# Query and key of a unit in one instruction, root rounds of four units, a ring of eight, layers written out

## What was changed

1. ScalarE's square and copy, VectorE's rotated product and sums of squares, and GpSimd's three passes take q and k of a unit in one instruction of 1024 columns instead of two of 512. The banks of q and k are released together.
2. A round of 14 root steps covers four units (66 columns) instead of two (33); its steps are spread over two iterations, seven in each. The lags grow to match, and the buffer of q and k has eight slots instead of four. GpSimd's product with the cosines works in place in that buffer, so the buffer t1 goes.
3. The loop over layers, in which several waits compared with a register, is written out, so that all waits are on constants.
4. The feed-forward part is placed anew: the layer-norm's four normalising instructions go from VectorE to ScalarE, the low parts of its result from VectorE to GpSimd, the copy of "a" with its bias on ScalarE goes and is folded into VectorE's product with the gate, and gate and "a" chunks come at other iterations. The projection of v lags by two units. The key buffer is laid out so that only every second tile copies the 32 columns of its neighbour. The split of the next layer's weights starts earlier.

```diff
-M_LAG, T_LAG, P_LAG, O_LAG, WO_LAG = 3, 4, 6, 7, 9
-ROUND = 14
-HEADS_W, ROUND_W = 33, 39
+V_LAG, M_LAG, T_LAG, P_LAG, O_LAG, WO_LAG = 2, 6, 7, 9, 10, 12
+ROUND, GROUP = 14, 4
+HEADS_W, ROUND_W = 66, 72
+RING = 8
...
-            with e.Fori(1, DEPTH) as layer:
-                for b in range(BATCH):
-                    body(layer * BATCH + b, b, layer)
+            for g in range(BODIES):
+                body(g, g % BATCH, g // BATCH)
...
 (TensorE, project)
-                    wait(pe, rotated, 2 * u - 1 + kind)
+                    wait(pe, rotated, u)
...
 (ScalarE)
-            def square(g, n, kind):
-                act.wait_ge(projected, 3 * u + kind + 1)
-                wait(act, reduced, 2 * u + kind - 1)
-                x = ps[:, P_BANK[kind], :]
-                nc.scalar.activation(sq[:, kind, :], x, ACT.Square).then_inc(squared, 1)
-                wait(act, summed, 2 * (u - 2) + kind + 1)
-                nc.scalar.activation(t1[:, slot(n, 0, 2), kind, :], x, ACT.Copy).then_inc(qk_copied, 1)
+            def square(g, n):
+                act.wait_ge(projected, 2 * u + 2)
+                wait(act, reduced, u)
+                x = ps[:, 0:2, :]
+                nc.scalar.activation(sq[:, :, :], x, ACT.Square).then_inc(squared, 1)
+                wait(act, tk, u - RING + 1)
+                nc.scalar.activation(qk[:, slot(n, 0, RING), :, :], x, ACT.Copy).then_inc(qk_copied, 1)
...
+                    if n == LNB_AT and ffn:
+                        act.wait_ge(ln_shift, g - 1)
+                        for t in range(TILES):
+                            m = nc.scalar.activation(xt[:, t, :], xt[:, t, :], ACT.Identity, bias=lnm[:, t:t + 1], scale=rn[:, 0, HEADS_W + t:HEADS_W + t + 1])
+                        m.then_inc(xt_normed, 1)
...
-                    if c is not None:
-                        act.wait_ge(a_done, i * NFC + (c + 1))
-                        nc.scalar.activation(hid[0:rows, c, :], W1B[0:rows, :], ACT.Identity, bias=b1_sb[0:rows, 0, c:c + 1]).then_inc(a_copied, 1)
...
 (VectorE)
+            def rotary(g, n):
+                x = ps[:, 0:2, :].rearrange("p k (h a d) -> p k h a d", a=2, d=DH // 2)[:, :, :, ::-1, :]
+                sin = rot[:, 1::2, t, :].rearrange("p k (o a d) -> p k o a d", o=1, a=2).to_broadcast([128, 2, 8, 2, DH // 2])
+                dve.wait_ge(qk_copied, u + 1)
+                wait(dve, summed, u - 1)
+                nc.vector.tensor_tensor(t2[:, s, :, :].rearrange("p k (h a d) -> p k h a d", a=2, d=DH // 2), x, sin, ALU.mult).then_inc(rotated, 1)
...
-                if n % 2 == 0:
+            def step(g, n, place):
+                if n % GROUP < 2:
+                    k = place + ROUND // 2 * (n % GROUP)
...
+            def a_times_gate(g, n, place):
+                    dve.wait_ge(gelu_done, i + 1)
+                    dve.wait_ge(a_done, i * NFC + c + 1)
+                    nc.vector.scalar_tensor_tensor(gate[0:rows, c, :], W1B[0:rows, :], b1_sb[0:rows, 0, c:c + 1], gate[0:rows, c, :],
+                                                   ALU.add, ALU.mult).then_inc(hid_done, 1)
...
-                        ln_normalise(xt, xt, lnr_bodies, newton, done, xt_normed, g - 2)
-                        nc.vector.tensor_tensor(xn_lo[:, :], xn[:, :], xn_hi[:, :].bitcast(F32), ALU.subtract).then_inc(xnl_ready, 1)
...
 (GpSimd)
+            def turn(g, n):
+                x = qk[:, slot(n, 0, RING), :, :].rearrange("p k (h d) -> p k h d", d=DH)
+                pool.wait_ge(qk_copied, u + 1)
+                nc.gpsimd.tensor_tensor(x, x, cos, ALU.mult).then_inc(cos_done, 1)
+            def add(g, n):
+                pool.wait_ge(cos_done, u + 1)
+                pool.wait_ge(rotated, u + 1)
+                nc.gpsimd.tensor_tensor(x, x, y, ALU.add).then_inc(summed, 1)
+            def mul(g, n):
+                pool.wait_ge(newton, (u // GROUP + 1) * ROUND)
+                pool.wait_ge(summed, u + 1)
+                nc.gpsimd.tensor_tensor(x, x, r, ALU.mult).then_inc(normed, 1)
...
+                    if n == LNB_AT and ffn:
+                        nc.gpsimd.tensor_tensor(xn_lo[:, :], xn, xn_hi[:, :].bitcast(F32), ALU.subtract).then_inc(xnl_ready, 1)
```

More of the change, by code:

```diff
@@ L172, in wait, with bodies @@
         def wait(e, s, value):
-            if not isinstance(value, int) or value > 0:
+            if value > 0:
                 e.wait_ge(s, value)
         def at_most(value, total):
-            return min(value, total) if isinstance(value, int) else value
+            return min(value, total)
         def live(i, total):
-            return not isinstance(i, int) or 0 <= i < total
-        def bodies(e, body):
-            for b in range(BATCH):
-                body(b, b, 0)
-            with e.Fori(1, DEPTH) as layer:
-                for b in range(BATCH):
-                    body(layer * BATCH + b, b, layer)
+            return 0 <= i < total
+        def bodies(body):
+            for g in range(BODIES):
+                body(g, g % BATCH, g // BATCH)
             body(BODIES, 0, None)
@@ L371, in _ @@
                     windows(t, t)
[L372 to L375, removed]
+                for tile in range(4, 16):
+                    windows(tile, tile % 4)
+                for layer in range(1, DEPTH):
                     load_raw(layer)
                     load_scales(layer)
-                    with sp.Fori(-16, 0, 4) as tile:
-                        for t in range(4):
-                            windows(layer * 32 + tile + t, t)
+                    for t in range(-16, 0):
+                        windows(layer * 32 + t, t % 4)
                     for t in range(16):
[L382 to L387, removed]
+                        windows(layer * 32 + t, t % 4)
+                        if t in (1, 3, 7, 8):
+                            {1: load_wo, 3: load_ln, 7: load_b1, 8: load_ff}[t](layer)
+                for tile in range(NTILES - 16, NTILES):
+                    windows(tile, tile % 4)
                 sp.wait_ge(wsplit_lo, DEPTH * 6)
@@ L435, in project @@
             def project(g, b, layer, n, kind):
-                u, h, t = unit(g, n, 0), half(n, 0), tslot(n, 0)
+                lag = V_LAG if kind == 2 else 0
+                u, h, t = unit(g, n, lag), half(n, lag), tslot(n, lag)
                 bank = ps[:, P_BANK[kind], :]
-                if isinstance(b, int) and b == 0 and n < 2:
-                    pe.wait_ge(wsplit_lo, layer * 6 + (3 * n + kind + 1))
                 if kind < 2:
-                    wait(pe, rotated, 2 * u - 1 + kind)
-                else:
+                    if b == 0 and n < 2:
+                        pe.wait_ge(wsplit_lo, layer * 6 + (2 * n + kind + 1))
+                    wait(pe, rotated, u)
+                else:
+                    if u % (UPB * BATCH) < 2:
+                        pe.wait_ge(wsplit_lo, u // (UPB * BATCH) * 6 + 5 + h)
                     wait(pe, v_copied, u)
@@ L509, in ffn_chunk, with feed_forward @@
                 m.then_inc(gate_done if part else a_done, 1)
+            def feed_forward(g, b, layer, n, place):
+                c, i = gate_chunk(g, n, place)
+                if c is not None:
+                    if c == 0:
+                        if b == 2 and layer is not None:
+                            pe.wait_ge(w1_lo_ready, layer + 1)
+                        wait(pe, xnl_ready, i + 1)
+                        wait(pe, res2, i)
+                    wait(pe, gate_copied, i * NFC + c)
+                    wait(pe, res1, res1_until(g, n))
+                    ffn_chunk(1, W1B, c, FROWS[c])
+                c, i = a_chunk(g, n, place)
+                if c is not None:
+                    wait(pe, gate_copied, i * NFC + NFC)
+                    wait(pe, hid_done, i * NFC + c)
+                    wait(pe, res1, res1_until(g, n))
+                    ffn_chunk(0, W1B, c, FROWS[c])
+                if n == 7 and place == 0 and live(g - 3, BODIES):
+                    if b == 3:
+                        pe.wait_ge(ffp_in, (layer + 1) * 64)
+                    wait(pe, hid_done, (g - 2) * NFC)
+                    wait(pe, res1, res1_until(g, n))
+                    for c, rows in enumerate(FROWS):
+                        m = nc.tensor.matmul(W1B, w2_sb[0:rows, c, :], gate[0:rows, c, :], start=c == 0, stop=c == NFC - 1)
+                    m.then_inc(down_done, 1)
             def body(g, b, layer):
@@ L540, in body @@
                         m.then_inc(wo_done, 1)
[L542 to L559, removed]
+                    feed_forward(g, b, layer, n, 0)
                     if live(unit(g, n, P_LAG), NUNITS):
@@ L562, in body @@
                         transposes(g, "p", n, dsub[:, slot(n, P_LAG, 2), :], tp)
-                    if now:
+                    if live(unit(g, n, V_LAG), NUNITS):
                         project(g, b, layer, n, 2)
@@ L581, in body @@
                         attend(g, n)
-            bodies(pe, body)
+            bodies(body)
```

(89 more changed lines are left out.)

325 lines of the change are left out of this document (144 added, 181 removed).

## The program it belongs to

```python
def attn_layer(x, Wqkv, qs, ksc, Wo):
    q, k, v = jnp.split(x @ Wqkv, 3, -1)          # 16 heads of 64
    q, k, v = (sh(q), sh(k), sh(v))
    q = l2norm(q) * qs
    k = l2norm(k) * ksc
    q = q * cos * scale + rotate_half(q) * sin * scale
    k = k * cos * inv + rotate_half(k) * sin * inv
    out = local_attention(q, k, v)                # softmax over the own and the previous window
    return out.transpose(0, 2, 1, 3).reshape(b, n, INNER) @ Wo

def ffn_layer(x, g, bln, W1, b1, W2, b2):
    xn = (x - mu) / jnp.sqrt(var + 1e-05) * g + bln
    a, gate = jnp.split(xn @ W1 + b1, 2, -1)
    return a * jax.nn.gelu(gate, approximate=False) @ W2 + b2

for i in range(DEPTH):                            # DEPTH = 6
    x = attn_layer(shift_tokens(x), ...) + x
    x = ffn_layer(shift_tokens(x), ...) + x
```

## Baseline

| | |
|---|---|
| median of 3 runs | 3964.12 us (3956.28 to 3980.36) |
| the profiled execution's own time | 3960.8 us |
| its span in the profile | 3959.0 us |
| TensorE busy (matmuls) | 3313.0 us, 84% |
| VectorE busy | 3240.9 us, 82% |
| GpSimd busy | 2868.1 us, 72% |
| ScalarE busy | 2690.9 us, 68% |
| chain that ended last, by engine | PE 52%, DVE 23%, issue 13%, ACT 7% |

### Profiler output for the unedited kernel

One profiled execution on the slowest core, in us unless ns is written; L12 is line 12 of the kernel. 1 busy time (PEld: TensorE's weight loads), 2 busy tenths in 40 slices (PEclk: granted clock), 3 DMA queues, 4 the chain that ended last, 5 costly groups with the idle time before them and its releaser, 6 DMA issues.

```text
span 3959.0 us, 167932 instructions
## 1 busy us (share of the span) xinstructions
PE 3313.0 (84%) x64656; PEld 2650.0 (67%) x64656; DVE 3240.9 (82%) x8124; ACT 2690.9 (68%) x5241; POOL 2868.1 (72%) x2504
## 2 busy tenths in 40 slices
PE   3888888888888888888888888888888888888868
PEld 2767667666766677666666666666676667666745
DVE  7788888888887888888888888888887888788856
ACT  3767767776767677766767776677766667766745
POOL 5878777777776777777777877787777777777700
PEclk9999999998998999999899999899999999999979
DMA  2222222222221222222222321222222222222211
GB/s 79 61 57 81 56 55 57 71 54 70 60 62 46 61 57 67 77 56 56 62 56 58 87 54 48 55 72 57 76 57 56 55 62 58 56 56 56 57 30 38
DMA packets 165755, 236.14 MB, mean 60 GB/s; under 512 B 44006, under 2 KB 64996, under 8 KB 164196
## 3 DMA queue, kind: packets, MB, share of 16 engines
q1 hardware_dynamic: 164964, 225.30, 21.9%
HBM read 21.75 MB, written 2.10 MB: 6 GB/s over the span
## 4 chain that ended last, share of the span: by engine, by line
PE 52%; DVE 23%; issue 13%; ACT 7%; POOL 1%; DVEq 1%; SPq 1%; ACTq 0%; DMA 0%; POOLq 0%
PE ps L449 16%; PE ps L456 12%; PE ps L496 5%; PE ps L474 5%; PE ps L539 5%; PE ps L508 5%; DVE xt L869 4%; DVE hid L1041 3%; DVE roots L905 2%; DVE roots L922 2%; DVE t L896 2%; DVE smax L1082 2%; ACT t L681 1%; PE ps L468 1%; ACT L695 1%
## 5 line engine op out<-in xcount | busy, mean ns | idle before, releaser
L1167 POOL TENSOR_TENSOR t<-t,rot 128x512 f32<-128x512 f32 x768 | 991.6, 1291 | 409.7 <-ACT t L681 398.2
L1171 POOL TENSOR_TENSOR qk<-t 128x512 f32<-128x512 f32 x768 | 984.7, 1282 | 301.0 <-issue 180.8
L896 DVE TENSOR_TENSOR t<-ps,rot 128x512 f32<-128x512 f32 x768 | 529.2, 689 | 502.0 <-ACT t L681 498.1
L1182 POOL TENSOR_TENSOR qk<-qk,roots 128x512 f32<-128x512 f32 x768 | 816.0, 1084 | 100.7 <-DVE roots L967 99.8
L679 ACT ACTIVATE sq<-ps 128x512 f32<-128x512 f32 x768 | 456.6, 595 | 475.1 <-PE ps L449 462.2
L449 PE MATMUL ps<-wqkv_hi,xh 128*128 128x512 f32 x1152 | 596.7, 518 | 211.1 <-POOL xl L1159 127.8
L456 PE MATMUL ps<-ident,qk 128*128 128x128 f32 x3072 | 501.3, 289 | 37.9 <-ACT xt L777 29.5
L456 PEld LDWEIGHTS ps<-ident,qk 128*128 128x128 f32 x3072 | 415.4, 151 | 170.7 <-POOL qk L1182 40.4
L905 DVE TENSOR_REDUCE roots<-sq 128x8 f32<-128x512 f32 x768 | 518.9, 676 | 0.0
L449 PE MATMUL ps<-wqkv_lo,xh 128*128 128x512 f32 x1152 | 482.4, 419 | 2.5 <-issue 2.4
L449 PE MATMUL ps<-wqkv_hi,xl 128*128 128x512 f32 x1152 | 481.7, 418 | 0.0
(11 more groups left out here) (118 smaller groups left out, 6498.1 us busy)
## 6 DMA issues: line engine op xcount, KB each, us to landing
vw<-v_sb SPq DMA_DIRECT2D x1152, 128.0 KB
vw<-v_sb SPq DMA_DIRECT2D x768, 64.0 KB, 2.0
wqkv_raw<-L_ffn_Wqkv SPq DMA_DIRECT2D x6, 1536.0 KB, 7.9
t<-L_attn_X SPq DMA_DIRECT2D x16, 256.0 KB, 2.8
wo_sb<-L_ffn_Wo SPq DMA_DIRECT2D x6, 512.0 KB, 4.0
out<-t SPq DMA_DIRECT2D x8, 256.0 KB, 2.3
w_raw<-L_ffn_W SPq DMA_DIRECT2D x6, 341.0 KB, 8.2
w_sb<-L_ffn_W SPq DMA_DIRECT2D x12, 57.0 KB
```

What stands on the lines that cost most here:

```text
L896: nc.vector.tensor_tensor(t2[:, s, kind, :].rearrange("p (h a d) -> p h a d", a=2, d=DH // 2), x, sin, ALU.mult).then_inc(rotated, 1)
L1167: nc.gpsimd.tensor_tensor(x, x, cos, ALU.mult).then_inc(cos_done, 1)
L1171: nc.gpsimd.tensor_tensor(qk[:, slot(n, 0, 4), kind, :], t1[:, s, kind, :], t2[:, s, kind, :], ALU.add).then_inc(summed, 1)
L1182: nc.gpsimd.tensor_tensor(x, x, r, ALU.mult).then_inc(normed, 1)
```

## A guess before measuring

Bodies alternate between a TensorE-only stretch and one through VectorE; TensorE's idle 10.3 us in each of 48 bodies makes 494 us winnable. Three quarters gives 3964 - 370, about 3590 us, range 3430 to 3770 us.

## On the chip

The edit cost 0.53% of the run time.

The changed kernel takes 3984.39 us (median of 18 runs) against 3962.9 us of the kernel before in the same series: 1.0053 times as long, 95% interval 1.0035 to 1.0071. No change by more than 1%, but clearly not the gain that was forecast. The profiled execution took 3994.08 us, its span is 3992.3 us.

A forecast was written before the change was run, and what follows sets the result against it.

The forecast's parts named there:

- the one for the layer norm that the prediction had read: In one body's chain of waits, TensorE waits for VectorE's four layer-norm instructions, 3.84 us.
- some 600 us of steps become about 390 us: VectorE's root steps: half the rounds of 14 go, with a reduce estimated at 290 ns at double width.
- the doubled reduce: VectorE's reduce in the root steps: 220 ns over 66 columns, estimated 290 ns at double width.
- the rival: Wide GpSimd and VectorE passes slow each other down: 10 us per unit on GpSimd, 4200 us; slower by over 1%: 0.07.
- The 370 us outside the bodies: Time outside the 48 bodies, taken as 3964 - 48 x 74.9 us and used in the 4200 us case.
- 120 us in all: VectorE's passes over q and k: joining saves fixed parts of passes of 689 and 676 ns; 1.22 us a pair.
- the loop from q's projection to VectorE's rotated product: Two projections, two ScalarE passes, one VectorE pass: about 5.7 us against TensorE's 7.6 us per unit; stalls in heavy units.
- three quarters of the 494 us: TensorE's idle time in the bodies: 10.3 us winnable in each of 48, of which 370 us was expected.
- roughly 550 us: Work taken off VectorE by fewer root rounds, joined q and k, and layer-norm instructions and low parts moved away.
- the four layer-norm instructions and the low parts: VectorE work that leaves that engine: 171.4 us for the layer-norm instructions and 62.2 us for the low parts.

## Afterwards

### Why the prediction was wrong

The prediction forecast 3590 us, a tenth faster, and the kernel came out at 3984 us against 3963 us.

**The main cause, as measured.** The change did remove waits of TensorE, among them the one for the layer norm that the prediction had read, about 412 us in all, but it brought about 486 us of new ones. Two parts of it were isolated and account for 168 us of the 394 us between the forecast and the measured time: even widths of the root rows, which let two short steps of VectorE last until a GpSimd instruction ends, and passes of 1024 columns, whose results come later than those of two halves. With odd instead of even widths of the root rows, and with ScalarE's and VectorE's passes over q and k cut into halves again, the kernel takes 3816.2 us, 0.961 of before (0.9587 to 0.9634). Alone, the odd widths gave 3910.7 us and the halves 3901.0 us. So without these two parts the change is a gain of 4%; with them it is a loss of half a per cent. The other 226 us were not isolated; what the traces show of them stands below.

**The first step that failed: "some 600 us of steps become about 390 us".** The estimate for the doubled reduce was right (290 ns estimated, 287 ns measured), and before the change all steps together took 585 us. But after it they took 625 us, because two of the 14 steps, integer operations of one input in SBUF, grew from 188 and 178 ns to between 1.3 and 1.6 us. In 95 of 98 executions each ends within 0.1 us behind the end of a GpSimd instruction; GpSimd's instructions last up to 2.4 us now. What turned this on is the width: with 69 and 75 columns the same steps take about 220 ns beside the same GpSimd instructions, and the kernel before, given 36 and 42 columns in place of 33 and 39, gets 1.33% slower (1.03 to 1.63%). Widths of 33 and 39 look arbitrary, and the prediction read the doubling as harmless. The Trainium skill, "VectorE: DVE Perf Modes" (Mode 2×_2P), says that an instruction with a single source, with source and destination in SBUF, takes both read ports when the outermost dimensions of source and destination are even, or odd and equal. The Trainium skill, "SBUF — State Buffer" (SBUF: two separate sides), says that a pair of ports is shared by VectorE and GpSimd, and that whichever starts first, a VectorE instruction in such a mode or a GpSimd instruction, holds the pair as an exclusive lock for its whole length. The runs agree with both, though no trace shows the ports themselves: one side of these steps is a plain row and the other the same row as groups of three, so 33 columns stand against 11 by 3, odd and unequal, and 66 against 22 by 3, both even; and only the even ones grew long.

**The prediction saw a neighbour of this and filed it under the rival.** It named the layer-norm instruction that takes 952 ns in the bodies and 342 ns outside as a sign that GpSimd and VectorE slow each other down, and priced it as all passes getting slower, with 4200 us. Wide passes did not slow down: the rotated product and the sums of squares took 1221 and 1207 ns, as estimated, and GpSimd's busy time fell to 2693 us. That the two engines hold each other up was right, but of the instructions that the change made wider the two integer steps alone show it in the changed kernel; those were the ones to ask about. (The 370 us outside the bodies in that sum are too many as well: the body that was read lasted 74.9 us, but the mean is 78.3 us, which leaves 206 us.)

**The second step that failed: joining q and k as a saving of "120 us in all".** As busy time this held: 1048 us of rotated products and sums of squares became 932 us. But VectorE's throughput was not what TensorE waited for; VectorE itself stood idle for 507 us before the joined rotated products until ScalarE's copy was there, as long as before the change (502 us), and for 289 us with ScalarE's and VectorE's passes cut into halves. A joined instruction can start only when k is projected too, and VectorE's next one only when ScalarE has passed over both. Cutting these passes in halves again raised VectorE's busy time by 121 us and made the kernel 83 us faster. The prediction had priced the loop from q's projection to VectorE's rotated product (about 5.7 us against 7.6 us of a unit) and let it fit in light units and stall in heavy ones. In one unit, with the feed-forward part in it, the loop did fit (5.35 us, from 1329.96 to 1335.31 us), but it was not the path that counted: what TensorE waits for there stands further down in VectorE's order, behind the sums of squares, the softmax sums and the two adds, and ends at 8.49 us.

**The step that failed with the most time in it: "three quarters of the 494 us".** The prediction expected that relieving VectorE by roughly 550 us would take 370 us off TensorE's idle time. The profiled executions show how little of such relief arrives there (times in us; idle is the span less the busy time; every kernel runs the same 64,656 matmuls):

| kernel | span | TensorE busy | TensorE idle | VectorE busy | mean granted clock |
|---|---|---|---|---|---|
| before | 3959.0 | 3313.0 | 646.0 | 3240.9 | 0.941 |
| changed | 3992.3 | 3279.9 | 712.4 | 3002.3 | 0.961 |
| changed, odd widths | 3914.5 | 3269.4 | 645.1 | 2773.9 | 0.963 |
| changed, ScalarE and VectorE in halves | 3895.1 | 3246.4 | 648.7 | 3123.1 | 0.977 |
| changed, odd widths and halves | 3820.9 | 3241.1 | 579.8 | 2864.7 | 0.976 |

With the odd widths alone VectorE is 467 us less busy than before the change, not far from the forecast 550 us, and TensorE idles as long as before. With both parts undone the idle time falls by 66 us in place of 370 us; the other 72 us of that kernel's gain are shorter busy time of TensorE, in the executions with the higher granted clock, a term that the prediction held fixed. It took idle time as something that goes when its present releasers go, but other waits took their place. In the kernel with both parts undone the trace shows 207.1 us of stalls inside attention runs against 90.8 us before; 115.5 us for ScalarE's copy of k, which stands behind the square and copy of a newer unit's q and k in ScalarE's order; and 91.7 us before feed-forward matmuls, 75.9 us of it for the bank that they take over from the down projection. Each of these is a reading of the trace, not an experiment, and why 226 us of the forecast are missing stays open to that extent. The longer lags also show at the end: from the last unit's q projection to the end of the kernel it is 207 us before and 229 us after.

**A part without a term.** Writing out the loop over layers is a part of the change that the prediction gave no value. Done alone in the kernel before, it made that one some 45 us faster (3918.6 us). Some of the 4% above may be owed to it; that it adds to the rest was not tested.

**Right:** the four layer-norm instructions and the low parts left VectorE, and TensorE's wait for the normalised tile went from 143.0 to 7.4 us. TensorE waits for GpSimd for only 5.1 us in all, though GpSimd is on the path through VectorE's integer steps. The costs of the wide instructions themselves were met within a per cent or two. Another wait went that the prediction does not name, so this is luck and not its merit: 127.8 us for the low parts of the projection's input became 3.9 us.

### What to carry to other kernels

Doubling a width is not only doubling a duration: for short instructions of VectorE beside a busy GpSimd, look in the trace at whether their ends coincide with GpSimd's, and mind odd and even counts. Joining two instructions pays where the engine's own time sets the pace; where another engine waits for the first result, as TensorE does here, the later start can cost time although the engine itself has less to do (83 us of the kernel's time lost, with 116 us of VectorE's busy time won). Before counting idle time as winnable, follow each wait to the next thing in the releaser's order: here 467 us less work for VectorE left TensorE's idle time as it was.

### What the runs showed of the hardware

- An integer step of 66 columns on VectorE took between 0.2 and 2.4 us, and each one over 0.4 us ended within 0.1 us behind a GpSimd instruction; with 69 or 75 columns none of the 98 executions of either step took over 0.24 us.
- Halves cost ScalarE almost nothing: the four half passes of a unit take 2.06 us from first start to last end (1369.54 to 1371.60 us), the two wide ones 1.94 us (1332.11 to 1334.05 us). One half lasts 0.6 us, but the next starts 0.48 us after it.
- TensorE stalls inside runs of attention matmuls that have no wait in between. Between 1000 and 3000 us of the changed kernel's trace there are 74 such stalls, and nine in ten end 2.2 to 2.9 us after the start of a 16,384-byte packet on the queue that the page calls "instruction" (518 of them, 8.49 MB); of moments picked at random in that stretch one in ten would. Why they grew from 90.8 to 186.5 us is open; writing out the loops alone brought them to 114.4 us.
